# Building a segment-sum mask from ten 128x128 comparisons instead of one 128x1280 comparison

**Profiler page.** One profiled execution on the slowest core, in us unless ns is written; L12 is line 12 of the kernel. 1 busy time (PEld: TensorE's weight loads), 2 busy tenths in 40 slices (PEclk: granted clock), 3 DMA queues, 4 the chain that ended last, 5 costly groups with the idle time before them and its releaser, 6 DMA issues. The chain is left out here.

```text
span 19840.9 us, 347099 instructions
## 1 busy us (share of the span) xinstructions
PE 13993.8 (71%) x105836; PEld 10177.6 (51%) x105836; DVE 7772.3 (39%) x15825; ACT 6089.5 (31%) x17350; POOL 14622.2 (74%) x15495
## 2 busy tenths in 40 slices
PE   4666688887888788878888788878888333333333
PEld 4555455555555555555555555555555333333333
DVE  2111255544555455545555455545554211121111
ACT  0111144444444444434444444444444000000000
POOL 5777577776777577767777577767776677767776
PEclk9999988888888888888888888888888555555555
DMA  3333222222222222222222222222222111110001
GB/s 70 75 75 75 64 63 64 64 61 60 64 64 63 57 64 64 63 58 63 64 64 63 57 64 64 63 58 65 63 64 60 28 26 26 26 24 14 14 14 19
DMA packets 1216403, 1077.17 MB, mean 54 GB/s; under 512 B 808924, under 2 KB 1059275, under 8 KB 1214257
## 3 DMA queue, kind: packets, MB, share of 16 engines
q1 hardware_dynamic: 517300, 716.31, 11.7%
q0 software_dynamic: 450144, 231.37, 9.1%
q10 hardware_dynamic: 248688, 126.31, 2.1%
HBM read 927.17 MB, written 145.58 MB: 54 GB/s over the span
## 5 line engine op out<-in xcount | busy, mean ns | idle before, releaser
L915 POOL DMA_INDIRECT xg<-feat,idxb x12504 | 12750.5, 1020 | 3616.5 <-issue 3451.9
L1010 PE MATMUL bank<-xm,ehg 128*128 128x384 f32 x18756 | 7603.3, 567 | 1909.4 <-DVE xm L943 1850.4
L943 DVE SCALAR_TENSOR_TENSOR xm<-iota_w,rk,xg 128x384 f32<-128x384 f32 x9378 | 5480.7, 617 | 5911.9 <-DMA xg<-feat,idxb 4674.5
L1010 PEld LDWEIGHTS bank<-xm,ehg 128*128 128x128 f32 x18756 | 4079.1, 223 | 4939.3 <-issue 3132.1
L1130 ACT ACTIVATE gb<-bank 128x384 f32<-128x384 f32 x9378 | 4478.6, 491 | 4389.9 <-PE bank L1010 4387.8
L1067 PE MATMUL bank<-xg,gb 128*128 128x32 f32 x6252 | 1392.5, 401 | 2858.1 <-DVE xg L976 1435.3
L1067 PEld LDWEIGHTS bank<-xg,gb 128*128 128x128 f32 x6252 | 1357.5, 331 | 2893.2 <-issue 2888.7
L915 POOL DMA_INDIRECT gb<-feat,idxb x1563 | 1610.8, 1031 | 452.1 <-issue 432.7
L1107 ACT ACTIVATE cp<-bank 128x32 f32<-128x32 f32 (+1 forms) x471 | 93.3, 198 | 5431.2 <-PE bank L1074 5429.3
L1027 PE MATMUL bank<-gb,w 128*32 128x120 f32 x60288 | 1740.4, 268 | 4.8 <-ACT ct L1144 4.8
L952 DVE COPY gs<-gsel 128x2 f32 (+1 forms) x1413 | 281.1, 199 | 3529.7 <-PE bank L1074 3469.0
(11 more groups left out here) (152 smaller groups left out, 6368.3 us busy)
## 6 DMA issues: line engine op xcount, KB each, us to landing
ehg<-ehid SPq DMA_DIRECT2D x942, 640.0 KB
xg<-feat,idxb POOLq DMA_INDIRECT x12504
ehid<-ehg ACTq DMA_DIRECT2D x157, 640.0 KB, 3.3
eft<-in_ef_t SPq DMA_DIRECT2D x157, 160.0 KB, 3.3
ehg<-in_ef_e SPq DMA_DIRECT2D x157, 160.0 KB
gb<-feat,idxb POOLq DMA_INDIRECT x1563
idxb<-in_srcg SPq DMA_DIRECT2D x1413, 5.0 KB
nodesum<-cp ACTq DMA_DIRECT2D x1413, 16.0 KB
```

The source lines that it names most:

```text
L915: pool.indirect_dma_start(out=xe[:, r, j, 0:D], out_offset=None, in_=feat[:, :], in_offset=bass.IndirectOffsetOnAxis(ap=idxb[:, r, j:j + 1 ...
L943: dve.scalar_tensor_tensor(xm[:, q, :].rearrange("p (i w) -> p i w", w=W), iota_w[:, None, :].to_broadcast([128, D, W]), rk[:, b, j:j + 1] ...
L1010: pe.matmul(ps[q][:, 0:D * W], lhsT=ehg[:, b, KF * j:KF * j + KF], rhs=xm[:, q, :], start=True, stop=True).then_inc(e_pt, 1)
```

**Old kernel.**

- measured times: 19851.07, 19852.58 and 19872.12 us, median 19852.58 us
- span of the profiled execution: 19840.9 us; no other time of it is listed
- GpSimd busy: 14622.2 us (74%)
- TensorE busy, matmul: 13993.8 us (71%)
- VectorE busy: 7772.3 us (39%), 15825 instructions
- comparison L965, 128x1280: 471 times, 1492 ns each, 702.8 us in all
- gather L915 into `gb` (sweep 0): 1563 times, mean 1031 ns
- gather L915 into `xg` (all other sweeps): 12504 times, mean 1020 ns

**Reference program.**

```python
h = relu(layernorm(x));  x = x + L0(h)   # mean of h[src] over dst, then relu(concat(h, mean) @ W + b)
h = relu(layernorm(x));  x = x + L1(h)   # 6 steps: msg = h[src] @ w_e(edge); sum over dst; GRU cell
h = relu(layernorm(x));  x = x + L2(h)   # (1 + eps) * h + segment_sum(relu(h[src] + edge_attr), dst)
h = relu(layernorm(x));  x = x + L3(h)   # segment_sum of dis[src] * w * dis[dst] * h[src], plus the self loop
```

**Patch.** For kinds 0, 2 and 3 the ten destination numbers of each partition are copied into `rk`, VectorE waits for that copy, and ten `tensor_scalar` comparisons of `iota_n` (128x128) with one column of `rk` as a scalar per partition fill the ten tiles of `member`. The last one gives the semaphore that the single comparison gave. The rest of the program stands as it was.

```diff
-                        dve.tensor_tensor(member[:, b, :, :], iota_n[:, None, :].to_broadcast([128, GT, WIN]),
-                                          dstrel_t[:, bass.ds(g * GT, GT), None].to_broadcast([128, GT, WIN]), ALU.is_equal
-                                          ).then_inc(e_mat, 1)
+                        dve.tensor_copy(rk[:, b, :], dstrel_t[:, bass.ds(g * GT, GT)]).then_inc(e_rk, 1)
+                        wait(dve, e_rk, g + 1)
+                        for j in range(GT):
+                            last = dve.tensor_scalar(member[:, b, j, :], iota_n[:, :], rk[:, b, j:j + 1], None, ALU.is_equal)
+                        last.then_inc(e_mat, 1)
```

**Predicted.** GpSimd's gathers were taken to bound sweeps 0, 2 and 3. Per group 0.85 - 0.2 = 0.65 us gained, over 471 groups 306 us plus a little, gave 19,535 us, 8 times in 10 between 19,430 and 19,650.

**After the run.** New time over old: 0.9816, so faster.

The changed kernel takes 19496.75 us (median, 19495.19 to 19501.49) against 19861.54 us of the kernel before in the same comparison: a ratio of 0.9816, 95% interval 0.9804 to 0.9828, or about 365 us less. The prediction was 19,535 us, with a range of 19,430 to 19,650.

What follows compares the result with a forecast made beforehand.

Steps and rivals of the forecast that it cites:

- GpSimd sets the pace, and VectorE time is free there: Sweeps 0, 2 and 3: GpSimd's gathers wait for no other engine; VectorE, waiting 6 us per group, can absorb longer comparisons.
- The size of the hold before: Gathers during the single 128x1280 comparison: of 1.0 us lost per group of ten, 0.85 us is due to that comparison.
- The size of the hold after: Gathers during the ten short comparisons: two per group lose about 0.1 us each, leaving 0.65 us gained per group.
- 306 us and a little more: Gain over 471 groups at 0.65 us each, plus a little where a short comparison does not block at all.
- a gather of the recurrent sweep: Began inside four shorter VectorE operations, took 1.11 us, 0.17 us over undisturbed; taken to show GpSimd gets in between instructions.
- The step that failed: A gather stops near its start until the VectorE instruction running then is over; GpSimd gets in between VectorE instructions.
- The strongest counter-case of the prediction: Ten pieces without waits keep GpSimd out 2.5 us; a gather loses 1.0 us more, about 20,320 us; chance of slower 0.11.

**Why the prediction was right.**

**The cause of the gain.** The kernel became 365 us faster because gathers issued by GpSimd no longer stand still while VectorE builds the mask: the one comparison that reads two tensors from SBUF for 1.49 us held them, and the ten short ones of one tensor and a scalar hardly do. In the three sweeps without recurrence GpSimd issues one gather after the other and waits for no engine, so every microsecond a gather loses is lost to the kernel. Over all gathers their busy time fell by 349.3 us and the span of the profiled execution by 347.5 us. Counted gather by gather in the traces, the one comparison of 128x1280 cost gathers 0.835 us per group, the ten short ones cost 0.059 us; times 471 groups the difference is 365 us, and the parts of the span ahead of the recurrent sweeps and behind them became 363 us shorter.

**GpSimd sets the pace, and VectorE time is free there.** This held: VectorE's time in these comparisons grew from 702.8 to 990.2 us, and the kernel got faster all the same.

**The size of the hold before.** The prediction put 0.85 us per group down to the long comparison; 0.835 us was measured.

**The size of the hold after, the term that was mis-sized.** The prediction let two gathers per group lose about 0.1 us each, 0.2 us in all. They lost 0.059 us. So it expected 306 us and a little more, and 365 us came: 19,535 us was forecast, 19,497 us measured. The prediction leant on a gather of the recurrent sweep that lost 0.17 us; by its rows the run of VectorE operations went on for 1.35 us from the start of that gather, not for 1.2 us.

**The step that failed: why a gather stops, and when it gets in.** The prediction said that a gather stops until the VectorE instruction running then is over, whatever it is, and that GpSimd gets in between instructions. Neither is so in general. With the long comparison kept whole and only its second tensor moved to PSUM, it still ran 1.49 us, but gathers inside it took 0.94 us, and the kernel took 19460.78 us, 0.9821 of the kernel before: all of the gain without a cut. So it is VectorE's reading of SBUF by way of a second tensor that stopped the gathers, which read their index column `idxb` from SBUF, and not its being busy. The Trainium skill says so (SBUF — State Buffer, "Who interferes with whom"): a VectorE instruction with two SBUF inputs contends with a GpSimd instruction that reads SBUF, as its second input comes through the read interface that both share. The traces agree, with 0.835 us lost per group against 0.002 us.

**Where luck came in.** The prediction reckoned with the cut alone and gave no weight to the other half of the change, one tensor and a scalar in place of two tensors. With the cut alone, each piece still of two tensors, the kernel took 19633.8 us, some 176 us less than the kernel before by the medians and 201 us less in the traces, where the prediction expected 306 us from cutting. That its forecast lay only 38 us from the measured time is so in part because the form of the pieces brought what the cut did not.

**One tensor is not enough to be harmless.** With one uncut comparison of 128x1280 against a scalar per partition (it compares all ten tiles with the destinations of the first, so the mask of nine tiles is left out), gathers that began shortly before it or during it lost 0.384 us per group, and the kernel took 19658.04 us (0.9921). It also held 50 gathers that had begun 0.13 to 0.52 us ahead of it (18.6 us in all); they ended 0.12 us after it, where a gather held near its start ends 0.82 us after. The uncut comparison took 886 ns where one of two tensors took 1492 ns. The Trainium skill (the same section) counts `tensor_scalar` among the operations that can enter a 2-port mode, which takes the port pair shared with GpSimd, and so can contend with it. The trace agrees, with 886 ns and 0.384 us.

**Cutting helps, but only in part by itself.** With ten short comparisons of two tensors each, gathers lost 0.394 us per group, and the kernel took 19633.8 us (0.9907). Gathers that began in the first 1.4 us of such a run lost 0.05 us on average; of the 346 that began between 1.4 and 1.8 us, 331 waited for the end of the whole run. The strongest counter-case of the prediction, that pieces without a wait between them keep GpSimd out, is thus real for pieces of two tensors, though for the last part of the run only. The change needs both of its halves: pieces short enough to wait for, and a form that leaves GpSimd room between them. That a piece of the scalar form leaves room because it is through its elements in about half the time (886 ns against 1492 ns for 1280 elements) is a guess that was not tried by itself, and the records of single pieces do not show it (median 281 ns against 283 ns). Nor was it settled why, with two tensors, gathers that begin early in the run get in and later ones do not.

**What to carry to other kernels.**

Where GpSimd issues gathers back to back and sets the pace, look at what VectorE reads meanwhile: a gather whose record is longer than its neighbours', and ends a fixed time after a VectorE instruction (0.82 us here, or 0.12 us), was probably held by that instruction. Then either take the second SBUF tensor away (an operand in PSUM, which cost one copy of ten columns per group here) or use the scalar form in short pieces; more VectorE time is a fair price as long as VectorE has waits to hide it in. Judge by the gathers' mean duration in the stage, not by VectorE's busy time.

**What the runs showed of the hardware.**

- A gather that is held near its start ends 0.81 to 0.82 us after the VectorE instruction that holds it, whether this is the long comparison of two tensors or the one against a scalar. As an undisturbed gather takes 0.94 us, the point at which it is held lies about 0.12 us after its start.
- A long comparison of two tensors that begins later in the gather costs it next to nothing (395 such gathers lost 0.5 us in all). The uncut comparison against a scalar holds gathers that have passed that point too: 50 of them lost 18.6 us in all and ended 0.12 to 0.13 us after it.
- A VectorE instruction of 128x1280 with one tensor in PSUM and one in SBUF runs in 1.49 us, no slower than with both in SBUF, and costs gathers 0.002 us per group.
- Ten short VectorE instructions without waits start about 0.20 us apart and last 0.28 us each by the records, so they overlap. Gathers get in between those of the scalar form (0.059 us lost per group), and only in part between those of two tensors (0.394 us), where 331 of the 346 gathers that began 1.4 to 1.8 us into the run waited for its end.
